# Softmax sums by a transfer from SBUF to SBUF, pair sums as a step of their own, maxima's rows on ScalarE's queue

### What is the reference?

```python
mod = (_silu(L0_c) @ L0_wmod).reshape(L0_c.shape[0], 6, 1, -1)
h = _layernorm(x) * (1 + ca) + sa
# attention: q, k with rotary embedding, causal softmax, output projection
scores = jnp.einsum('bhqd,bhkd->bhqk', q, k) / jnp.sqrt(jnp.asarray(dk, jnp.float32))
weights = jax.nn.softmax(jnp.where(causal_mask, -jnp.inf, scores), axis=-1)
out = jnp.einsum('bhqk,bhkd->bhqd', weights, v)
x = x + ga * jnp.einsum('bsi,oi->bso', out, Wo)
h = _layernorm(x) * (1 + cb) + sb
x = x + gb * _L0_ffn_ref(h, ...)   # top-2 routing, capacity 640 per expert
```

### What does the change do?

- The sums of a unit go from `attnT` straight to `sums` in four transfers, SBUF to SBUF; the tensor in HBM and its semaphore go.
- The pair sum is a step of its own, `joined`. For the pair that ends in group 1 it comes in group 2 at step 31, and the product there at 23 in place of 22, so that the rotation `rot3` (22) stands before it. For the pair that ends in group 3 it comes at step 22 of the next group 0, right behind the product.
- `O0`, `O1`, `R0`, `s20` and `O2` come at steps 27, 28, 29, 30 and 31 in place of 25, 27, 28, 29 and 30.
- The maxima's rows are issued by ScalarE, at step 7 (half 1) and 20 (half 0), in place of SyncE.

```diff
-EVERY = [(2, "parts1"), (4, "M1"), (5, "evac1"), (5, "turned1"), (13, "recip"), (14, "parts0"), (16, "evac0"),
-         (16, "M0"), (18, "turned0"), (22, "normal")]
-POST = {0: [(8, "wos"), (25, "O0"), (27, "O1"), (28, "R0"), (29, "s20"), (30, "O2"), (32, "O3"), (33, "R1"),
+EVERY = [(2, "parts1"), (4, "M1"), (5, "evac1"), (5, "turned1"), (7, "rows1"), (13, "recip"), (14, "parts0"), (16, "evac0"),
+         (16, "M0"), (18, "turned0"), (20, "rows0"), (22, "normal")]
+POST = {0: [(8, "wos"), (27, "O0"), (28, "O1"), (29, "R0"), (30, "s20"), (31, "O2"), (32, "O3"), (33, "R1"),
             (34, "s21"), (35, "a20"), (35, "O4"), (37, "n20"), (37, "O5")],
...
+    if g == 2:
+        out = [x for x in out if x[1] != "normal"] + [(23, "normal"), (31, "joined")]
+    elif g == 0 and b:
+        out.append((22, "joined"))
...
-            def max_rows(u, hf):
-                emptied(sp, (f"M{hf}", u))
-                cols = slice(BANK * hf, BANK * (hf + 1))
-                for part in range(2):
-                    sp.dma_start(stk[MROW + part:MROW + part + 1, u % 2, 0, :, cols],
-                                 mT[HU * part:HU * part + HU, cols]).then_inc(mrow_ready[u % 2][hf], 16)
-
-            def sums_to(u):
-                sp.wait_ge(pv_copied, u * 2 + 2)
-                sp.dma_start(io["sums"], attnT[DK - u % 2:P:32, u % NA]).then_inc(sums_out, 16)
-
-            def sums_from(u):
-                sp.wait_ge(sums_out, u * 16 + 16)
-                sp.dma_start(sums[:], io["sums"].rearrange("i (p c) -> (i p) c", p=P // HU)).then_inc(sums_in, 16)
+            def sums_out(u):
+
+                sp.wait_ge(pv_copied, u * 2 + 2)
+                for i in range(HU):
+                    row = 32 * i + DK - u % 2
+                    sp.dma_start(sums[32 * i:32 * i + 32],
+                                 attnT[row:row + 1, u % NA],
+                                 ).then_inc(sums_in, 16)
...
                 if u:
-                    sums_to(u - 1)
-                max_rows(u, 1)
+                    sums_out(u - 1)
                 if u:
-                    sums_from(u - 1)
                     recip_to(u - 1)
...
-                if ahead:
-                    max_rows(u + 1, 0)
...
-                if u % 2:
-                    pool.wait_ge(attn_ready, u + 1)
-                    pair, odd = attnT[:, (u - 1) % NA], attnT[:, u % NA]
-                    tt(pair, pair, odd, ALU.add).then_inc(pair_ready, 1)
+
+            def add_pair(u):
+
+                pool.wait_ge(attn_ready, u + 1)
+                pair, odd = attnT[:, (u - 1) % NA], attnT[:, u % NA]
+                tt(pair, pair, odd, ALU.add).then_inc(pair_ready, 1)
...
                 if name == "O0":
                     normalise(UNITS - 1)
+                    add_pair(UNITS - 1)
...
+            def max_rows(u, hf):
+                emptied(act, (f"M{hf}", u))
+                cols = slice(BANK * hf, BANK * (hf + 1))
+                for part in range(2):
+                    act.dma_start(stk[MROW + part:MROW + part + 1, u % 2, 0, :, cols],
+                                 mT[HU * part:HU * part + HU, cols]).then_inc(mrow_ready[u % 2][hf], 16)
...
+                elif name in ("rows0", "rows1"):
+                    ahead, hf = half_of(name)
+                    max_rows(unit(b, g) + ahead, hf)
...
             def reciprocal(u):
-                dve.wait_ge(sums_in, u * 16 + 16)
+                dve.wait_ge(sums_in, (u + 1) * (16 * HU))
```

More of the change, by code:

```diff
@@ L110, in steps @@
     last = (b, g) == (B - 1, NU - 1)
-    out = [x for x in EVERY if not (last and x[1] in ("parts0", "M0", "turned0"))
+    out = [x for x in EVERY if not (last and x[1] in ("parts0", "M0", "turned0", "rows0"))
            and not ((b, g) == (0, 0) and x[1] in ("evac1", "recip", "normal"))]
+    if g == 2:
+        out = [x for x in out if x[1] != "normal"] + [(23, "normal"), (31, "joined")]
+    elif g == 0 and b:
+        out.append((22, "joined"))
     if b:
@@ L296, in attention_block @@
         pv_copied = sem("pv_copied")
-        sums_out = sem("sums_out")
         sums_in = sem("sums_in")
@@ L466, in _ @@
                 stack(0, 1, w, 0)
-            max_rows(0, 0)
             x_rows_in(1)
@@ L503, in _ @@
             last = UNITS - 1
-            sums_to(last)
-            sums_from(last)
+            sums_out(last)
             recip_to(last)
@@ L626, in do @@
                     normalise(unit(b, g) - 1)
+                elif name == "joined":
+                    add_pair(unit(b, g) - 1)
                 elif name == "wos":
@@ L750, in _ @@
             act.wait_ge(consts, CONSTS)
+            max_rows(0, 0)
             for p in range(NT // 2):
@@ L1572, in build @@
     io["scr"] = nc.dram_tensor("scr", (B, 2, P, 6, S), BF16, kind="Internal").ap()
-    io["sums"] = nc.dram_tensor("sums_d", (HU, S), F32, kind="Internal").ap()
     io["rsums"] = nc.dram_tensor("rsums_d", (HU, S), F32, kind="Internal").ap()
```

### What does the profiler show before the change?

How to read it: one execution, slowest core, us unless ns; L and a number is a source line. 1 busy time by engine, 2 the same in 40 slices (tenths; PEclk the granted TensorE clock), 3 DMA queues, 4 the chain that set the end, 5 groups by cost and what they waited for, 6 DMA issues and landing times. The chain is left out here.

```text
span 1244.1 us, 19358 instructions
## 1 busy us (share of the span) xinstructions
PE 1029.5 (83%) x6932; PEld 640.2 (51%) x6932; DVE 744.5 (60%) x1639; ACT 594.6 (48%) x1163; POOL 504.1 (41%) x665
## 2 busy tenths in 40 slices
PE   6389898988998988998888898420999999999996
PEld 3143243434333334333334331210999999999996
DVE  6579586686786685786575881121645745744642
ACT  3126565564655564665564666021634533633531
POOL 5403165234365544466534437334141341242142
PEclk9789898998998998998898998755899999999998
DMA  4546332211223321222321211212544543543321
GB/s 143 154 137 222 81 101 86 62 51 40 71 84 119 107 68 40 70 85 87 99 69 39 71 36 43 81 35 68 161 85 120 144 94 102 154 100 87 90 43 22
DMA packets 84064, 110.43 MB, mean 89 GB/s; under 512 B 11952, under 2 KB 71743, under 8 KB 83970
## 3 DMA queue, kind: packets, MB, share of 16 engines
q1 hardware_dynamic: 64176, 75.45, 20.0%
q0 software_dynamic: 13888, 27.70, 9.9%
q10 hardware_dynamic: 5906, 6.06, 1.4%
HBM read 74.89 MB, written 37.28 MB: 90 GB/s over the span
## 5 line engine op out<-in xcount | busy, mean ns | idle before, releaser
L850 DVE TENSOR_REDUCE mx<-psS 128x1 f32<-128x512 f32 (+3 forms) x608 | 379.7, 657 | 184.9 <-PE psS L1118 99.7
L717 ACT ACTIVATE ring<-psT 128x512 f32<-128x512 f32 (+1 forms) x608 | 333.1, 575 | 236.8 <-PE psT L1131 233.4
L1131 PE MATMUL psT<-stk 98*128 98x512 bf16 (+3 forms) x768 | 234.0, 341 | 38.4 <-ACT ring L717 21.9
L1115 PE MATMUL psS<-stk 96*128 96x512 bf16 (+3 forms) x768 | 241.2, 338 | 27.6 <-DMA stk<-scr 20.8
L1434 PE MATMUL psH<-dT,w_hi 128*128 128x320 f32 x1024 | 233.7, 312 | 1.5 <-DVE dT L1499 1.5
L647 POOL TENSOR_SCALAR_AFFINE_SELECT ring<-ring 128x128 f32<-128x128 f32 (+2 forms) x352 | 120.4, 355 | 226.0 <-ACT ring L717 218.7
L1131 PEld LDWEIGHTS psT<-stk 98*128 98x128 bf16 x768 | 67.6, 98 | 231.1 <-ACT ring L717 151.4
L1154 PE MATMUL psO<-ring,va 128*32 128x512 f32 (+7 forms) x1536 | 172.2, 522 | 14.4 <-POOL ring L647 10.6
L1434 PEld LDWEIGHTS psH<-dT,w_hi 128*128 128x128 f32 x1024 | 174.4, 189 | 1.9 <-issue 1.8
L1397 POOL DMA_INDIRECT out<-eo,place x40 | 62.5, 1563 | 242.7 <-DVEq L1543 235.4
L1434 PE MATMUL psH<-dT,w_lo 128*128 128x320 f32 x512 | 158.6, 310 | 0.0
(11 more groups left out here) (146 smaller groups left out, 1280.8 us busy)
## 6 DMA issues: line engine op xcount, KB each, us to landing
ring<-in_w SPq DMA_DIRECT2D x48, 512.0 KB, 4.0
stk<-scr SPq DMA_DIRECT2D x64, 192.0 KB
scr<-parts POOLq DMA_DIRECT2D x12, 768.0 KB, 4.2
stk<-scr SPq DMA_DIRECT2D x64, 128.0 KB
disp<-attnT ACTq DMA_DIRECT2D x8, 660.0 KB
dx<-disp SPq DMA_DIRECT2D x8, 660.0 KB, 5.6
stk<-scr SPq DMA_DIRECT2D x64, 64.0 KB
rsum<-rsums_d SPq DMA_DIRECT2D x64, 64.0 KB
```

Source lines behind the costliest of these rows:

```text
L717: nc.scalar.activation(prob[:, (u * UT + n) % NPROB, 0:w], psT[:, n % 2, 0:w], ACT.Exp, scale=DK ** -0.5).then_inc(exp_done, 1)
L850: v.tensor_reduce(mx[:, s, heads[0]:heads[0] + nh, i], psS[:, k % NS, 0:w * nh].rearrange("p (h w) -> p h w", h=nh), AX.X, ALU.max).then_i ...
L1115: ins = mm(out, stk[0:MROW, s, 0, h, P * i:P * (i + 1)], stk[0:MROW, s, 1, h, a:e], start=True, stop=not diag)
L1131: ins = mm(out, stk[:, s, 1, h, P * j:P * (j + 1)], stk[:, s, 0, h, a:e], start=True, stop=True)
```

### How long did it take before?

| | |
|---|---|
| median of three runs | 1250.44 us (1247.93 to 1251.75) |
| the profiled execution, its own time | 1245.89 us |
| span of the profile | 1244.1 us |
| attention part | about the first 785 us of the span |
| PE, DVE, ACT, POOL busy in the whole span | 83%, 60%, 48%, 41% |
| mean granted clock of TensorE | 0.923 of full speed |

### What was expected?

PE was taken to set attention's pace, busy about 52 of every 60 us, so gains come from its waits: 7 + 9 - 4 - 2 = 10 us, 1240 us from 1250.4, range 1229 to 1250.

### Did it help?

New time over old: 0.9744, so faster.

The change made the kernel 2.6% faster: the median is 1217.95 us over five runs (1211.06 to 1224.64) against 1249.93 us over five runs of before, ratio 0.9744 with a 95% interval of 0.9714 to 0.9774. The profiled execution took 1211.06 us, the quickest of the five; its span is 1209.3 us against 1244.1.

What follows compares the result with a forecast made beforehand.

Steps and rivals of the forecast that it cites:

- A sum moved out of the group before helps nothing by itself.: Attention, pair sum on POOL: moving it out of the group before was claimed to bring no gain by itself.
- Pair sum, 7 us: Output projection's wait for the pair sum, 17.1 us in three places: projection two steps later hides 7 us over three.
- The direct sums, no gain to speak of: Shorter route of the sums: little inside attention, and about as long as the present 3.5 us at its end.
- Maxima's rows, 9 us: Second pass's wait for the maxima's rows: 9 of 14.7 us back by issuing them on ScalarE's queue.
- The landing in "some 3 us": Maxima's rows in attention: on ScalarE's queue they should land in some 3 us, against 6.4 us from issue to PE's release.
- ScalarE's charge, 4 us: Loss charged in attention for 64 issues of about 0.6 us and a wait for DVE's copy in ScalarE's order: 4 us.
- its rival, 20 to 25 us: Rows' two issues delay the exponentials at all 32 places, PE losing 20 to 25 us: 1256 us; chance of slower 0.12.
- Waits elsewhere, 2 us: Allowance for waits that turn up elsewhere after the change, place not named: 2 us lost.

### Why was the prediction wrong?

The main cause, worth 22 of the 32 us by itself, was not in the prediction's sum. In group 2 of three batches POOL did, at step 22, the product and the pair sum (2.46 and 2.34 us) and only then the rotation `rot3` of the next batch's queries and keys. ScalarE's copy of the rotated parts waited for it, in ScalarE's own order ahead of the next exponentials, and PE waited for those. Before the change, timeline of POOL and ScalarE in one such place (start, length, line, operation, idle before and its releaser), and the wait of PE in this stretch:

```profile
379.72 2.46 POOL L591 TENSOR_TENSOR attnT<-attnT,rsum 128x1024 f32<-128x1024 f32 x1
382.26 2.34 POOL L595 TENSOR_TENSOR attnT<-attnT 128x1024 f32<-128x1024 f32 x1
...
385.78 1.26 POOL L568 TENSOR_TENSOR rt<-rt 128x512 f32<-128x512 f32 x1
387.07 0.62 ACT L704 CAST parts<-rt 128x512 bf16<-128x512 f32 x1 [5.45 <-POOL rt L568]
```

```profile
PE psT L1131 <- ACT ring L717: 5.1, 1, 5.1
```

After it, the rotation stands first, and the pair sum starts ten microseconds after the product:

```profile
369.81 1.36 POOL L559 TENSOR_TENSOR rt<-rt 128x512 f32<-128x512 f32 x1
371.03 2.44 POOL L582 TENSOR_TENSOR attnT<-attnT,rsum 128x1024 f32<-128x1024 f32 x1
371.20 0.62 ACT L700 CAST parts<-rt 128x512 bf16<-128x512 f32 x1 [0.71 <-POOL rt L559]
...
380.68 2.41 POOL L588 TENSOR_TENSOR attnT<-attnT 128x1024 f32<-128x1024 f32 x1
```

ScalarE waits 0.7 us where it waited 5.45. With POOL's steps (product and pair sum behind the rotation, and the pair sum at step 31) as the only change the kernel took 1226.85 us against 1249.12, 22 of the 32 us; with the whole change but these steps it took 1233.81 us, 16 us more than with them. With product and sum still back to back but behind the rotation it took 1234.03 us against 1249.95, so the order alone is worth about 14 to 16 us. Most of the rest of the 22 lies just behind group 2, where the maxima's rows wait behind stack loads that need POOL's last rotated parts: with the pair sum ahead of those parts one such stretch took 17.8 us, with the pair sum behind them 13.1.

Point by point:

- **"A sum moved out of the group before helps nothing by itself."** This step failed. The prediction looked only at who waits for the pair sum, and in group 2 nobody does. It did not ask what stood behind the pair sum on POOL. The sign was in the profile before: PE's largest wait in attention was 21.9 us for the exponentials, with a longest of 5.1 us, and three of its waits were of that length.
- **The granted clock was left out.** A stretch of group 2 went from 35.49 to 30.19 us. PE's busy time in it fell from 29.91 to 27.23 us for the same 185 matmuls, the idle rest from 5.6 to 3.0 us: half the gain is clock, 0.90 before and 1.00 after. In the kernel before, the granted clock still stood at 1.00 (2.4 GHz) for the first 4.1 us in which PE idled; it then fell to 0.50 (1.2 GHz) and stayed there through the next 5.9 us, in which PE was busy all the time. The stretch of the stall, cut there (length, busy us of PE, PEld, DVE, ACT, POOL with counts, granted clock, DMA share, GB/s):

```profile
383.16:387.30 4.14, 0.01 (x1) 0.00 (x0) 0.00 (x0) 0.23 (x1) 3.88 (x3) 1.00 0.38 139
...
388.24:394.12 5.88, 5.88 (x21) 2.40 (x21) 2.96 (x6) 4.15 (x8) 1.17 (x4) 0.50 0.11 37
394.12:406.61 12.49, 12.49 (x101) 6.08 (x97) 8.32 (x16) 7.36 (x14) 7.66 (x15) 1.00 0.30 101
```

By this trace a stall of 5.1 us costs about 2.7 us more in slower matmuls behind it. The Trainium skill, page "TensorE: Matmul & The Clock Gate", section "What's actually happening", says that the throttled state is the default and that activity releases it; the trace agrees, 0.90 in the three stretches with the stall and 1.00 in the same three without.
- **Pair sum, 7 us.** The waits went as forecast: 17.1 to 9.9 us. With the projection's steps put later and nothing else the kernel took 1244.10 us against 1249.12, 5 us. In the whole change group 0 gained 12.0 us, the waits plus the clock, which returned to 1.00 in two of three places. That it returned there, and hardly with the steps alone, at waits of nearly the same length, is not explained by these runs.
- **The direct sums, no gain to speak of.** Right for the end of attention, where PE waits 14.8 us against 14.5. Inside it the step was wrong: with the direct sums alone the kernel took 1258.85 us against 1249.12, 10 us slower, since the rows' issues stood behind four issues of the sums on SyncE and PE's wait for the rows went from 14.7 to 29.7 us. The move of the rows to ScalarE takes this cost away: with both, and the projection's later steps, but without POOL's steps of group 2, PE's wait for the rows was 9.9 us. So the two parts must be judged together.
- **Maxima's rows, 9 us.** With the rows by ScalarE alone the kernel took 1241.40 us against 1249.12, 8 us; the wait itself fell by 5 us (14.7 to 9.5), not by 9. That the time came near the 9 is in part luck, for the term knew nothing of the clock: the stretch with the 4.2 us wait rose from 0.81 to 1.00. The reason given, that the rows stood behind the stack loads, fits the one place it was read from: there PE was released 6.4 us after the issue, and 4.2 us on ScalarE's queue; on SyncE's queue it was 5.9 us with the last stack load issued 1.4 us before the rows, and 4.2 us with it issued 2.4 us before. In the other four places with a wait of over a microsecond the queue gave little or nothing (2.9 to 4.7 us before, 4.0 to 4.1 us by ScalarE); there the rows gained mostly where their issue came sooner, by up to 1.4 us, as it no longer stood behind that of the sums. The Trainium skill, page "DMA: Bandwidth & Descriptors", section "Queues, rings and completion order", says that each transfer engine goes round the queue rows it has work for, a packet of each in turn; a transfer on another queue then does not stand behind the whole of the loads, and the 4.2 us against 6.4 agree. The landing in "some 3 us" was too short: with the rows by ScalarE alone it took 4.0 to 4.2 us in all five places where PE waited.
- **ScalarE's charge, 4 us, and its rival, 20 to 25 us.** Neither is to be seen: with the rows by ScalarE alone PE waits 21.5 us for the exponentials, against 21.9.
- **Waits elsewhere, 2 us.** PE's wait for the causal cuts rose from 10.6 to 15.4 us, 1.6 us in each group 2, where the pair sum now stands at step 31 ahead of the cuts; the term was sized 3 us too low. The rise is there with POOL's steps alone (16.1 us) and not without them (10.6 us).

By parts alone the differences are 22, 5, 8 and minus 10 us, 25 in sum; the whole gives 32. The parts are not independent: the sums' loss and the move of the rows belong together, and all parts but POOL's steps of group 2 give 16 us together, where alone they add up to 3. POOL's steps and the rows also gain partly in the same stretch, 17.8 to about 13 us by either.

### What carries over to other kernels?

When an operation is moved within an engine's order, ask what stood behind it, and not only who waits for its result: a result that nobody needs soon can hold up one that three engines need. Look for waits whose longest is far over the rest, here 5.1 us in a line of 21.9, and follow the chain of two or three engines behind it. A stall of several microseconds of TensorE is to be priced with the slower matmuls behind it, from the granted clock of its stretch. Count the issues of a queue as work in a fixed order: four small issues in place of one cost 10 us until the urgent transfer behind them went to another queue.

### What was not expected of the hardware?

- 64 issues of about 0.6 us each on ScalarE's queue (median 585 ns) did not lengthen PE's waits for the exponentials: 21.5 us in all against 21.9.
- The clock does not follow from the length of the wait alone. In the stretches of group 0 a wait of 3.0 us for the pair sum went with a granted clock of 1.00 twice after the change, and with 0.90 once in the kernel without POOL's steps of group 2, where 2.6 us went with 0.95. A wait of 3.1 us went with 0.95, those of 3.3 to 4.1 us with 0.90, those over 5 us with 0.86 to 0.95. What decides it these runs do not show.
